# The last tile of a gated attention and FP4 feed-forward kernel: filler matmuls, a split spread, and scales and output on VectorE

## The diff under test

It touches the last tile (31) and the steps after it. TensorE gets extra matmuls of masks into the bank of Q, which nobody reads any more: 7 ahead of the last attended values, 6 ahead of the last output projection and 7 behind the feed forward that follows it, 9 and 25 around the feed forward of tile 30, 2 behind the last transposes. Two of the four DMAs of the last spread are issued by ScalarE. The last tile's block scales are computed by VectorE instead of GpSimd, and its scaling and output add, once a ScalarE and a GpSimd operation, are one VectorE operation that reads PSUM.

```diff
@@ sync
-                for c in range(NQ):
+                for c in range(NQ if t < LAST else NQ // 2):
...
             def store(t):
-                sp.wait_ge(out_ok, t + 1)
+                if t == LAST:
+                    sp.wait_ge(last_ok, 1)
+                else:
+                    sp.wait_ge(out_ok, t + 1)
@@ gpsimd
-                if valid(i - 3):
+                if valid(i - 3) and i - 3 < LAST:
                     output(i - 3)
...
-                if valid(i - 1):
+                if valid(i - 1) and i - 1 < LAST:
                     block_scales(i - 1)
@@ scalar
+            def spread_last_P():
+                act.wait_ge(PT_ok, NT)
+                act.wait_ge(PV_mm, LAST)
+                for c in range(NQ // 2, NQ):
+                    q = slice(QD * c, QD * c + QD)
+                    act.dma_start(PBD[q, c, :], PT[q, :]).then_inc(pbd_in, 16)
...
                     steps_of_y(i - 2)
+                if i == LAST:
+                    spread_last_P()
...
-                if valid(i - 3):
+                if valid(i - 3) and i - 3 < LAST:
                     scale_F(i - 3)
@@ vector
+            def last_scales():
+                def b(k):
+                    return blk[:, k, :]
+
+                dve.wait_ge(bmax_ok, NT)
+                dve.tensor_scalar(b(1), b(0), k6[:, 0:1], F8_MAX, ALU.mult, ALU.min).then_inc(last_qs, 1)
+                dve.wait_ge(last_qs, 1)
+                dve.tensor_scalar(b(3), b(1), FLOOR8, A8, ALU.max, ALU.mult).then_inc(last_qs, 1)
+                dve.wait_ge(last_qs, 2)
+                dve.tensor_tensor(b(4), b(1), b(3), ALU.add).then_inc(last_qs, 1)
+                dve.wait_ge(last_qs, 3)
+                dve.tensor_tensor(b(5), b(4), b(3), ALU.subtract).then_inc(last_qs, 1)
+                dve.wait_ge(last_qs, 4)
+                dve.tensor_scalar(b(6), b(5), 2.0 ** -9, ts[:, :], ALU.max, ALU.mult).then_inc(last_qs, 1)
+
+            def last_output():
+                dve.wait_ge(F_mm, NT)
+                dve.wait_ge(x1b_ok, NT)
+                dve.scalar_tensor_tensor(out=R[:, LAST % RING, :], in0=b_dF[:, :], scalar=oscale[:, :],
+                                         in1=R[:, LAST % RING, :], op0=ALU.mult, op1=ALU.add).then_inc(last_ok, 1)
...
                     block_max(i - 1)
+                if i - 1 == LAST:
+                    last_scales()
...
                 step(i)
+            last_output()
@@ tensor
-            def warm(n):
+            def warm(n, bank):
                 for _ in range(n):
-                    pe.matmul(b_PV[:, :], maskA[:, :], maskB[:, :], start=True, stop=True)
+                    pe.matmul(bank[:, :], maskA[:, :], maskB[:, :], start=True, stop=True)
...
+                if i - 1 == LAST:
+                    warm(6, b_Q)
                 if valid(i - 1):
                     project_o(i - 1)
...
+                if i - 2 == LAST:
+                    warm(9, b_Q)
                 if valid(i - 3):
                     feed_forward(i - 3)
+                if i - 1 == LAST:
+                    warm(7, b_Q)
+                if i - 2 == LAST:
+                    warm(25, b_Q)
...
+                if i == LAST:
+                    pe.wait_ge(Q_raw, NT)
+                    warm(7, b_Q)
                 if valid(i):
                     attend(i)
...
                 if valid(i - 2):
                     transpose_xdq(i - 2)
+                if i - 2 == LAST:
+                    warm(2, b_Q)
```

More of the change, by code:

```diff
@@ L34, in build @@
     RING = 7
+    LAST = NT - 1
     def valid(t):
@@ L101, in build @@
         w_in = [[sem(f"w_in{w}{h}") for h in range(2)] for w in "kqvof"]
+        last_qs, last_ok = sem("last_qs"), sem("last_ok")
         small_in, bqk_in, bv_in, gbo_in, gbf_in = (sem(n) for n in ("small_in", "bqk_in", "bv_in", "gbo_in", "gbf_in"))
@@ L690, in block_max @@
                                   apply_absolute_value=True).then_inc(bmax_ok, 1)
+            def last_scales():
[16 more added lines that the diff above has]
+                                         in1=R[:, LAST % RING, :], op0=ALU.mult, op1=ALU.add).then_inc(last_ok, 1)
             def over_scale(t):
-                dve.wait_ge(qs, 5 * t + 5)
+                if t < LAST:
+                    dve.wait_ge(qs, 5 * t + 5)
+                else:
+                    dve.wait_ge(last_qs, 5)
                 dve.reciprocal(blk[:, 7, :], blk[:, 6, :]).then_inc(inv_ok, 1)
@@ L1025, in step @@
                     transpose_xdq(i - 2)
+                if i - 2 == LAST:
+                    warm(2, b_Q)
             pe.wait_ge(set_dve, 1)
-            warm(10)
+            warm(10, b_PV)
             pe.wait_ge(set_pool, 5)
```

## The computation

```python
x = x + tanh(g_xattn) * attention(layernorm(x), ctx, ctx)
#   attention: Q, K, V = projections; score = einsum('bshd,bsgd->bshg', Q, K)
#   softmax over g; einsum('bshg,bsgd->bshd', weight, V); @ Wo.T + bo
x = x + tanh(g_ffn) * ffn(layernorm(x))
#   ffn: bs_q = float8_e4m3(clip(amax(block of 16) / (6 * scale), 0, 448))
#        xq = round_e2m1(x / (bs_q * scale)); out = (xq * bs_q) @ wdq.T * output_scale + bias
```

## Where the time went without the edit

| | |
|---|---|
| median of 3 runs | 543.41 us (543.41 to 544.82) |
| profiled execution | 544.53 us, span 542.7 us |
| PE (TensorE) busy | 502.2 us, 93% |
| DVE (VectorE) busy | 466.0 us, 86% |
| POOL (GpSimd) busy | 394.7 us, 73% |
| ACT (ScalarE) busy | 353.2 us, 65% |
| chain that ended last | PE 82%, DVE 9%, ACT 3% |
| issue to landing, PBD<-PT | 2.0 us (median) |

### Its profile

How to read it: one execution, slowest core, us unless ns; L and a number is a source line. 1 busy time by engine, 2 the same in 40 slices (tenths; PEclk the granted TensorE clock), 3 DMA queues, 4 the chain that set the end, 5 groups by cost and what they waited for, 6 DMA issues and landing times.

```text
span 542.7 us, 11593 instructions
## 1 busy us (share of the span) xinstructions
PE 502.2 (93%) x4006; PEld 377.2 (70%) x4006; DVE 466.0 (86%) x787; ACT 353.2 (65%) x858; POOL 394.7 (73%) x431
## 2 busy tenths in 40 slices
PE   6676899999999999999999999999999999999561
PEld 2555677777777777777777777777777777777330
DVE  2789999999998998989989899989899998998742
ACT  2663767667776667666677766766667776666542
POOL 3547576788777778778887777777788777776533
PEclk9798999999999999999999999999999999999865
DMA  7855335555554455555555545554555555343301
GB/s 249 313 151 141 97 80 133 152 147 145 147 151 123 136 156 137 127 146 144 146 147 151 141 124 145 148 145 120 148 143 147 146 153 130 91 114 90 87 19 39
DMA packets 104025, 73.92 MB, mean 136 GB/s; under 512 B 73632, under 2 KB 73632, under 8 KB 103968
## 3 DMA queue, kind: packets, MB, share of 16 engines
q1 hardware_dynamic: 103536, 73.18, 49.3%
q10 hardware_dynamic: 432, 0.00, 0.0%
HBM read 39.60 MB, written 16.78 MB: 104 GB/s over the span
## 4 chain that ended last, share of the span: by engine, by line
PE 82%; DVE 9%; ACT 3%; issue 2%; DMA 2%; POOL 1%; SPq 1%; POOLq 0%; ACTq 0%; DVEq 0%
PE bank L881 21%; PE bank L883 20%; PE bank L882 20%; PE bank L951 5%; PE bank L938 5%; PE bank L875 5%; PE bank L981 5%; DMA wraw<-in_L_xattn_Wq 2%; DVE wraw L754 1%; DVE WTl_o L595 1%; DVE wblk L724 0%; DVE wraw L623 0%; DVE oN L670 0%; DVE wraw L759 0%; DVE QA L643 0%
## 5 line engine op out<-in xcount | busy, mean ns | idle before, releaser
L332 POOL TENSOR_TENSOR R<-fs,R 128x512 f32<-128x512 f32 x32 | 42.0, 1314 | 82.1 <-ACT fs L490 82.1
L881 PE MATMUL bank<-WTh_k,cTh 128*128 128x512 f32 x128 | 54.5, 426 | 4.6 <-DVE WTl_k L595 4.6
L881 PE MATMUL bank<-WTh_v,cTh 128*128 128x512 f32 x128 | 56.1, 438 | 0.0
L476 ACT ACTIVATE cl<-bank 128x512 f32<-128x512 f32 x32 | 19.1, 597 | 55.8 <-DVE bank L705 55.8
L288 POOL TENSOR_TENSOR QA<-QA,bqA 128x512 f32<-128x512 f32 x32 | 54.1, 1690 | 1.7 <-DVE QA L643 1.7
L881 PE MATMUL bank<-WTh_o,oTh 128*128 128x512 f32 x128 | 51.7, 404 | 3.0 <-DVE oTl L674 3.0
L643 DVE STREAM_TRANSPOSE QA<-qN 128x512 f32<-128x512 f32 x32 | 34.6, 1082 | 21.7 <-ACT qN L434 21.6
L882 PE MATMUL bank<-WTl_k,cTh 128*128 128x512 f32 x128 | 51.5, 402 | 0.0
L883 PE MATMUL bank<-WTh_k,cTl 128*128 128x512 f32 x128 | 51.4, 401 | 0.0
L712 DVE SCALAR_TENSOR_TENSOR xdq<-cl,blk 128x512 bf16<-128x512 f32 x32 | 49.9, 1559 | 1.3 <-ACT cl L478 1.3
L883 PE MATMUL bank<-WTh_o,oTl 128*128 128x512 f32 x128 | 51.0, 399 | 0.0
(11 more groups left out here) (133 smaller groups left out, 1425.3 us busy)
## 6 DMA issues: line engine op xcount, KB each, us to landing
R<-in_x SPq DMA_DIRECT2D x32, 256.0 KB, 4.3
cin<-in_ctx SPq DMA_DIRECT2D x32, 256.0 KB, 3.0
xin<-in_x_T SPq DMA_DIRECT2D x32, 256.0 KB, 3.0
KBD<-KA SPq DMA_DIRECT2D x128, 64.0 KB, 2.0
v_scratch<-vN SPq DMA_DIRECT2D x32, 256.0 KB, 2.0
VV<-v_scratch SPq DMA_DIRECT2D x32, 256.0 KB, 3.3
PBD<-PT SPq DMA_DIRECT2D x128, 64.0 KB, 2.0
out<-R SPq DMA_DIRECT2D x32, 256.0 KB, 4.8
```

What stands on the lines that cost most here:

```text
L332: pool.tensor_tensor(R[:, t % RING, :], fs[:, :], R[:, t % RING, :], ALU.add).then_inc(out_ok, 1)
L881: pe.matmul(bank[:, :], h_, WTh[i][:, k, :], start=(k == 0), stop=False)
```

## A guess before measuring

Near the end the last tile's own chain between engines was taken as the bound, no longer TensorE's volume. Gains of 2.1 + 0.95 + 1.05 + 1.0 = 5.1 us gave 538.3 us, range 537.2 to 540.8.

## Measured

Faster: a run takes 0.76% less time than it did.

The changed kernel takes 539.71 us (median of 4 runs, 539.28 to 539.9) against 543.93 us for the kernel before in the same comparison (543.41 to 544.82). The ratio is 0.9924, with a 95% interval of 0.9904 to 0.9945.

A forecast was written before the change was run, and what follows sets the result against it.

The forecast's parts named there:

- The clock and the order of VectorE: Last output projection: fillers keep 2.4 GHz, so about 3.0 us, not 5.5; gated add still waits for VectorE's tile-before rounding.
- one drop: Near the end: granted clock falls to 0.50, the 1.2 GHz level, after TensorE idles waiting for the spread of P.
- The size of that step: Start of the last gated add: near 519.45 rather than 521.62 us, 2.1 us gained, not 3.7.
- The gain of 5.1 us: Whole change: sum of gated add 2.1, block scales 0.95, transposes and feed forward 1.05, output 1.0.
- The later terms: After the last gated add: block scales 0.95 us, transposes and feed forward 1.05, output 1.0 gained.
- From the end of the block maximum to the reciprocal: Last tile's block scales: 2.1 us become five tiny VectorE operations of 0.23 us each, 1.15 us; 0.95 gained.
- Transposes and feed forward at full clock: Last transposes and feed forward at 2.4 GHz: 0.2 and 0.85 us gained.
- The output: After last feed forward: 2.06 us become one 0.75 us VectorE operation plus about 0.3 us wait for GpSimd; 1.0 gained.
- The spread: Last spread of P, from two queues: two issues of about 0.6 us end sooner, P lands some 1.2 us earlier.
- the forecast 517.9 us: End of the last output projection, from earlier P and the clock kept at 2.4 GHz together.
- The way to slower: Clock falls between fillers: 25 take 10.7 us, not 5.3, ahead of last transposes; others delay projection; about 545.5 us; slower 0.03.

## Looking back

### Why the direction and the mechanism were right, and the gain 0.9 us too large

The gain has two causes of nearly equal weight: TensorE's clock in the last steps, which the fillers kept up, and the two moves to VectorE. With the fillers alone the kernel took 541.29 us against 543.78, 2.5 us less (95% interval 1.7 to 3.3); with the block scales and the output add moved alone it took 541.83, 1.95 us less (1.4 to 3.2); the sum, 4.4, is about the 4.2 us that the whole change measured. With both and all spreads in one queue it took 539.68 us, so on top of the moves the fillers gave 2.15 us, and on top of the fillers the moves gave 1.6. Which of the two is larger these times don't settle. On top of both, the second queue gives nothing: the whole change took 539.71 us.

**The clock and the order of VectorE: right.** The prediction said that fillers keep TensorE at 2.4 GHz, that the last output projection then takes about 3.0 us, and that the gated add still waits for the rounding steps of the tile before, so that only part of this counts. After the change the granted clock was 1.00 throughout 510 to 530 us, where before it was 0.50 from 515 to 520 and again 0.50 from 535 to 540. The prediction read this as one drop; there were two, with 0.80 from 520 to 525 between them, which changes none of its terms. After the change the projection took 3.06 us instead of 5.49, and the gated add started 1.51 us after its end (519.80 against 518.29). With 16 fillers ahead of the projection instead of 6 it ended 1.08 us later, and the time (539.58 us) and the start of the gated add stayed: VectorE's order is the limit there. The Trainium skill, in TensorE: Matmul & The Clock Gate, Part 1, has 1.2 and 2.4 GHz as the two levels between which activity switches the clock; the rates here agree: the projection's matmuls start 0.43 us apart where the granted clock was 0.50 and 0.23 us apart where it was 1.00.

**The size of that step: too large, and it is the term that missed.** The prediction put "2.1 us gained" on the start of the gated add, 519.45 instead of 521.62 us. In the profile that it read, the start of the last transposition of P and the gated add lie 14.96 us apart; in a second profile of the same kernel they lie 13.92 apart, because the clock fell later (the attended values took 1.08 us and not 1.49, and the projection began 0.39 us earlier) and rose about 0.9 us before the projection ended (it took 4.84 us and not 5.49). The kernels with fillers have 12.67 to 12.85. So the same step is worth 2.1 us against the first profile and 1.1 against the second, whose execution of 543.65 us lies near the medians of the kernel before (543.21 to 543.93). The gain of 5.1 us was thus that of one long execution, 544.53 us, and it was taken off the median, 543.41 us. Off that execution's own time it gives 539.4 us, and 539.90 was measured for the profiled one after. The sum itself was thus right for the trace it was read from (5.1 predicted, 33.10 to 28.09 us measured, 5.0); how far that execution was from the median was the miss. Against the second profile the whole stretch shrank from 32.06 to 28.09 us, 4.0 us, as the timed 4.2. The Trainium skill, in the same part, has the point of the switch vary from run to run, since the window in which activity is judged runs freely; the traces agree that it varies, with the clock back at about 519.8 us in one execution of the kernel before and, in the other, the last matmul of the projection, begun at 520.96 us, still taking 0.63 us.

**The later terms: right.** From the end of the block maximum to the reciprocal: 0.95 us less was predicted, 0.86 measured (from 2.11 to 1.25, five operations of 0.18 to 0.24 us). Transposes and feed forward at full clock: 1.05 predicted, 1.06 measured (from 3.25 to 2.19 us between the end of the dequantising operation and that of feed forward). The output, from the end of feed forward: 1.0 predicted, 0.97 measured (from 2.06 to 1.09), with the wait of 0.3 us for GpSimd's bias add that it had named: that add ended at 534.17 us, feed forward at 533.95, and the output add started at 534.29. That wait exists only with the fillers: the moves shorten the part behind the start of the gated add by 2.13 us alone and by 1.80 on top of them.

**The spread: worth nothing here, and not quite free.** The probabilities (P) were said to land 1.2 us earlier from two queues, and they landed 0.95 earlier. Only 0.30 of this reached the start of the projection, behind ScalarE's layer norm and VectorE's block maximum of the tile before. The projection did end near the forecast 517.9 us, at 518.0 counted as in the first profile, but by luck: it began 1.16 us earlier there, 0.86 of it with one queue, because the clock was up in the attended values and transposes too. The prediction also said that nothing moves the tile before's chain; but the two issues kept ScalarE for 1.45 us, its next clamp began 0.24 us later and VectorE's reciprocal for the tile before 0.18. With the second queue the gated add starts 0.18 us later than with one, too little to see in the times. Without fillers the second queue came with more: with the moves and the second queue the kernel took 540.92 us, with the moves alone 541.83. In their profiles the projection began 0.78 us earlier and took 0.34 us longer. How much of the difference is P and how much the moment at which the clock rose, these runs don't tell. Without the fillers 2.9 us of gain are left (543.78 to 540.92), so next to the second queue the fillers are worth 1.2 us and not 2.15.

**The way to slower**, 545.5 us, needed the clock to fall among the fillers. It didn't in the profiled runs: the 25 fillers took 5.56 us.

### What to carry to other kernels

At the end of a pipeline, where a matmul engine idles between the steps of a last tile, look at the granted clock: filling the gaps with matmuls into an unused bank can pay (2.5 us of 543.8 here), up to the point where another engine's order takes over, and that point is read from who runs right ahead of the consumer. When a term of the sum hangs on the moment at which the clock switches, subtract the gain from the time of the very execution whose trace you read, or take a second profile before trusting the term; here one kernel had 14.96 and 13.92 us for the same stretch. Splitting DMA issues over a busy compute engine moves its later work too, so check what stands behind them.

### What was not expected of the hardware

The kernel before kept the low clock for different times in the same stretch of work: the gated add came 14.96 or 13.92 us behind the start of the last transposition of P, and 13.78 in a kernel that was unchanged up to there. Its timed runs beside the experiments spread over 2.8 us (542.11 to 544.89), and they go with the mean granted clock of the run: 0.973 in the four of 542.11 to 542.32 us, 0.967 in all from 542.92 to 543.88, 0.961 to 0.970 in those above 544. Not all of this lies at the end. The last transposition of P began at 507.57 us in the profile with the moves alone and at 508.15 in the one with the fillers alone, ahead of every operation that differs, and at 506.55 to 506.95 in the other six; in those two the granted clock was 0.50 from 15 to 20 us of the span, in the others 0.65 to 0.80. How a run's time splits between start and end wasn't measured.

Two DMA issues took ScalarE's queue 1.45 us and SyncE's 1.16 us, four took SyncE's 2.41. With two queues the last issue ended 0.94 us sooner and P landed 0.95 us sooner. The Trainium skill, in Trainium Kernel Development and Optimization, Key Constraints, says that issuing from several engines saves only the issue time, as all queues share the same DMA engines; the trace agrees.

The dequantising operation of VectorE took 0.69 us when it began before GpSimd's add, as at 521.60 us in the kernel after (the add, begun at 521.84, then took 1.58 us instead of 1.26), and 1.65 us when it began behind it. From the timeline without the fillers:

```profile
521.62 1.26 POOL L337 TENSOR_TENSOR R<-fs,R 128x512 f32<-128x512 f32 x1 [4.04 <-ACT fs L502]
521.78 1.65 DVE L750 SCALAR_TENSOR_TENSOR xdq<-cl,blk 128x512 bf16<-128x512 f32 x1
```

It ended at 523.43 us, 0.55 behind GpSimd's operation. The Trainium skill, in SBUF — State Buffer, SBUF: two separate sides, has a port pair that whichever of the two engines starts first holds for its whole instruction, where the VectorE operation has two inputs in SBUF and the GpSimd operation reads SBUF. These rows agree. It cost the last tile nothing: from the start of the gated add to its block maximum lie 4.83 us here (519.98 to 524.81) and 4.83 in the kernel after.
